# A Mamba stage on one core: one scan of 1024 columns per state, started by a small addition, second token block's sum one step later

## The chip, the cores and the metric

One core of a Trainium2 chip runs the whole program in one launch. The metric is the device time in microseconds (us) of that launch; lower is better. Engines are called as in the profile: PE (TensorE), DVE (VectorE), ACT (ScalarE), POOL (GpSimd) and SP (the queue that issues DMAs). Each engine works through its own program in order, and engines wait for one another through semaphores.

## The reference

The program computes one layer of a tower for 8 sequences. Per sequence it has 256 tokens of 256 features and one class token in front. Three parts follow one another: a state-space kernel that makes the tokens, a Mamba block, and a mixture of 8 experts with 2 experts per token. The change lies in the Mamba block, whose recurrence is this:

```python
dt = softplus(x_dbl[..., :1] @ dt_proj_w.T + dt_proj_b)
dA = jnp.exp(jnp.einsum('bld,dn->bldn', dt, A))          # A = -exp(A_log)
dBx = jnp.einsum('bld,bln,bld->bldn', dt, Bs, xc)
def step(h, inp):
    dA_t, dBx_t, C_t = inp
    h = dA_t * h + dBx_t
    y_t = jnp.einsum('bdn,bn->bd', h, C_t)
    return (h, y_t)
```

Here d runs over 512 inner channels, n over 16 states, and t over the 257 positions of a sequence. In front of the recurrence stand a normalisation, a projection, a convolution over 4 taps with SiLU, and the projections that give dt, B and C; behind it a gate with SiLU(z), the output projection, the residual, two more normalisations and the logits of the router.

## The kernel before

**Tiling.** A group is one sequence: 256 tokens (GT), which are 2 blocks (CH) of 128. The 512 channels are 4 tiles (KD) of 128 partitions. The class token is worked out once beforehand, and its state h0 (128 partitions x 4 tiles x 16 states) is where every sequence's recurrence starts. The Mamba stage runs over 8 groups and, in each, over 16 states n; such a step is one state of one group, and `it = g * NS + n` counts them.

**A step.** For state n: POOL makes `bx` (dt times x times B, tokens on partitions, L730); PE transposes its 8 tiles of 128x128 into two PSUM banks with channels on partitions (`to_channels`, L1202); ACT makes `da` = exp(dt * A) in 4 instructions (`da_of`, L841); DVE runs the recurrence in 4 scans of 256 columns, one per channel tile (`scan_of`, L1013), each with `h0` as its first value, and writes `hs`; PE transposes `hs` back to tokens on partitions, one bank for each of the two token blocks (`to_time`, L1220). The sum over the states is made block by block: block 0 always by DVE (`add_of`, L1028, into `yt`), block 1 by DVE for the states 4, 8, 12 and 15 and else by ACT, which scales the bank into `cy` (`cy_of`, L860), and POOL, which adds it (L738). State 0 is written by ACT for both blocks.

**Order.** All engines follow the same scheme (`steps`): for each n first `scan` of group g, then a share of `finish` of group g - 1 (gate, output projection, normalisations, logits), then a share of `project` of group g + 1 (normalisation to dt and dtx). The dictionary `TURNS` says at which n each share runs. Groups 1 to 6 have both shares, group 0 has only `project`, and group 7 only `finish`. In step n the engines do this for the recurrence:

- PE: `to_time` of state n - 1, then `to_channels` of state n + 1, then finish and project.
- DVE: the scans of n, then `add_of` of n - 1 (both blocks where both are DVE's).
- ACT: `da` of n + 1, then `cy` of n - 1.
- POOL: `bx` of n + 2, then the addition of n - 2.

`hs` has 2 buffers, `da` and `bx` 4 each, and the PSUM banks of the transposed `bx` two pairs. The semaphores `bt_ready`, `da_ready` and `scanned` count halves of a state (2 of the 4 channel tiles).

**Shares that matter below.** At n = 5 DVE adds the residual to the output projection (L1171) and takes its statistics (L994, L999). POOL turns these into 1/sqrt and shift (L713 to L719), ACT normalises at n = 6 (L878) and then copies the projection to `xdt` (L925). PE makes dt's product in two halves at n = 6 and 7 (`dtv`, L1268) and ACT takes each (L934, L935), the second at n = 8, where it also makes `uu` = exp(-|v|) (L942). At n = 9 POOL makes `ww` = 1 + uu (L776), DVE corrects for its rounding (L1078), POOL subtracts (L780), ACT takes the logarithm (L953), and at n = 10 DVE adds up dt (L1082). At n = 3 POOL gates the previous group (L799) and makes tap 0 of the convolution (L764), and DVE adds three taps (L1049), the other half at n = 4.

Of the kernel before, what the change touches and what calls it, by code (L numbers as in the profile page):

```python
# [23 lines left out]
P = 128  # L24
# [24 lines left out]
def vit_tower_kernel(nc, x, s4, cls, w_in, dpar, dtw_row, w_xp, w_out, ln_rows, w_g, c_fc, c_proj,  # L49
                     ident_in, tri_in, iota_in, tok_in, out):  # L50
    ctx = ExitStack()
    with ctx:
# [457 lines left out]
        with stage:  # L510
            def sa(name, shape, dt=F32):
# [27 lines left out]
            hs = sa("hs", [P, 2, KD, GT])  # L539
# [21 lines left out]
             bt_ready, da_ready, scanned, ht_ready, y0_added, y1_added, cy_ready, yp_added, merged, tu_ready, tu_dve,  # L561
# [4 lines left out]
                "bt_ready da_ready scanned ht_ready y0_added y1_added cy_ready yp_added merged tu_ready tu_dve "  # L566
# [6 lines left out]
                pool=dict(rstdp=1, tap0=(3, 4), one_u=9, rel=9, dtx=11, merge=1, gate=3, rstd2=6, h1=6, rstd3=7),  # L573
                act=dict(xn=1, ln2=6, xt=8, xnt=1, xin=(2, 4), silu=(5, 5), xd=6, dtv=(7, 8), u=8, lnw=9, dtxt=(12, 13), xtt=9, logit=10),
# [125 lines left out]
            def _(pool):  # L700
                turn = TURNS["pool"]
                g_ = nc.gpsimd
                g_.memset(xin[:, :, 0:TAPS - 1], 0.0).then_inc(edge_ready, 1)

# [45 lines left out]
                def project(g, s, n):  # L750
# [15 lines left out]
                    if n == turn["one_u"]:  # L766

                        if at_front(g):
                            pool.wait_ge(u_half, 1)
                            g_.tensor_scalar(ww[:, half(0), :], uu[:, half(0), :], 1.0, 1.0, ALU.add, ALU.mult).then_inc(one_u_half, 1)  # L770
                            pool.wait_ge(u_ready, 1)
                            g_.tensor_scalar(ww[:, half(1), :], uu[:, half(1), :], 1.0, 1.0, ALU.add, ALU.mult).then_inc(one_u_ready, 1)
                            return
# [52 lines left out]
            def _(act):  # L826
# [7 lines left out]
                def da_of(g, s, n):  # L834
# [45 lines left out]
                def project(g, s, n):  # L880
# [45 lines left out]
                    for kk in range(2):  # L926
# [10 lines left out]
                        if at_front(g):  # L937
                            act.wait_ge(absv_ready, 2 * kk + 2)
                            a(uu[:, half(kk), :], absv[:, half(kk), :], ACT.Exp, scale=-1.0).then_inc((u_half, u_ready)[kk], 1)
                    if n == turn["u"] and not at_front(g):  # L940
                        act.wait_ge(absv_ready, KD * (g + 1))
                        a(uu[:, :, :], absv[:, :, :], ACT.Exp, scale=-1.0).then_inc(u_ready, 1)  # L942
                    if n == turn["lnw"]:
                        unit("bc")
                        a(bc[:, s, :, :], P_BANK[:, 0:CH * XD].rearrange("p (c m) -> p c m", c=CH), ACT.Copy).then_inc(pu_took, 1)
                        if at_front(g):
                            act.wait_ge(one_u_half, 1)
                            a(lw[:, half(0), :], ww[:, half(0), :], ACT.Ln).then_inc(lnw_half, 1)
                            act.wait_ge(one_u_ready, 1)
                            a(lw[:, half(1), :], ww[:, half(1), :], ACT.Ln).then_inc(lnw_ready, 1)  # L950
                        else:
# [929 lines left out]
```

## Time and profile before

| | |
|---|---|
| Time, median of 3 runs | 1048.26 us |
| Lowest and highest of them | 1041.57 and 1048.49 us |
| The profiled execution's own time | 1044.49 us |
| Its span, first to last instruction | 1042.7 us |
| Mean granted TensorE clock | 0.913 of full speed |
| Busy: DVE, PE, POOL, ACT | 831.1, 765.2, 689.4, 533.1 us |

The profiled execution is one further run; 1.8 us of its time lie around its span. The Mamba stage's scans run from 151.7 to 715.8 us of it. Before it the state-space kernel and the class token are worked out, after it come the router and the experts.

### The profile page before, as it was taken

The page shows a single profiled execution, that of the slowest core. Times are in us where ns is not written, and L with a number is a line of the kernel's source. Part 1 is how long each engine was busy: PE and PEld are TensorE (multiplying, and loading weights), DVE is VectorE, ACT ScalarE, POOL GpSimd, SP SyncE. Part 2 cuts the span into 40 slices and gives each one's busy share as a digit, 9 for nine tenths or more (in the row PEclk, how much of TensorE's full clock was granted, in tenths as well). Part 3 has the DMA queues.
Part 4 walks back from the last instruction along what each step waited for, and adds up shares of the span by engine and source line. Part 5 has one row for each costly group of instructions (what it writes and reads, how often), then busy time and mean ns, then how long its engine had stood idle before and what let it go on. Part 6 is the DMA issues. An engine that isn't in the chain of part 4 may idle for free. (4 is left out here: it accounts for less than half of the span.)

```text
span 1042.7 us, 19038 instructions
## 1 busy us (share of the span) xinstructions
PE 765.2 (73%) x5998; PEld 688.6 (66%) x5998; DVE 831.1 (80%) x1424; ACT 533.1 (51%) x1189; POOL 689.4 (66%) x777
## 2 busy tenths in 40 slices
PE   0545457778777687686687787666149999999998
PEld 0545335666766576575576666565139999999998
DVE  7996239999999998998998999997786565575652
ACT  2101267766776757767567668662005443344431
POOL 4863125776976875868858769772355677787773
PEclk9999969898798998898997989987559999999999
DMA  4011101000100001001001000000213333434320
GB/s 142 1 42 38 46 1 31 1 1 21 32 2 28 26 2 47 6 1 51 2 10 40 1 10 31 2 20 1 101 53 113 124 92 114 142 86 134 112 57 28
DMA packets 36564, 46.69 MB, mean 45 GB/s; under 512 B 14118, under 2 KB 27324, under 8 KB 36226
## 3 DMA queue, kind: packets, MB, share of 16 engines
q1 hardware_dynamic: 28994, 32.94, 9.9%
q0 software_dynamic: 6912, 12.66, 4.0%
q8 instruction: 36, 0.59, 0.2%
q14 instruction: 46, 0.38, 0.1%
q10 hardware_dynamic: 576, 0.13, 0.1%
HBM read 33.57 MB, written 11.81 MB: 44 GB/s over the span
## 5 line engine op out<-in xcount | busy, mean ns | idle before, releaser
L1013 DVE TENSOR_TENSOR_SCAN hs<-da,h,bank 128x256 f32<-128x256 f32 x512 | 339.5, 724 | 11.8 <-PE bank L1202 6.8
L1220 PE MATMUL bank<-ident,hs 128*128 128x128 f32 x1024 | 158.6, 301 | 88.5 <-DVE yt L1028 85.0
L841 ACT ACTIVATE da<-dt,neg_a 128x256 f32<-128x256 f32 x512 | 216.5, 503 | 0.1
L1220 PEld LDWEIGHTS bank<-ident,hs 128*128 128x128 f32 x1024 | 127.1, 155 | 119.1 <-DVE hs L1013 90.8
L730 POOL TENSOR_SCALAR bx<-dtxt,bc 128x512 f32<-128x512 f32 x256 | 184.7, 738 | 13.9 <-ACT dtxt L958 8.6
L1202 PE MATMUL bank<-ident,bx 128*128 128x128 f32 x1024 | 150.9, 297 | 4.0 <-POOL bx L730 4.0
L1799 PE MATMUL bank<-w2s,hts 128*112 128x256 f32 x1152 | 139.3, 281 | 0.0
L1202 PEld LDWEIGHTS bank<-ident,bx 128*128 128x128 f32 x1024 | 132.6, 156 | 6.3 <-POOL bx L730 4.0
L1799 PEld LDWEIGHTS bank<-w2s,hts 128*112 128x112 f32 x1152 | 135.3, 175 | 0.1
L1784 PE MATMUL bank<-xes,w1s 128*128 128x306 f32 (+1 forms) x768 | 116.4, 312 | 5.7 <-DVE xes L1625 5.7
L1784 PEld LDWEIGHTS bank<-xes,w1s 128*128 128x128 f32 x768 | 115.0, 191 | 5.8 <-issue 5.8
L738 POOL TENSOR_TENSOR yp<-yp,cy 128x512 f32<-128x512 f32 x80 | 103.2, 1290 | 16.7 <-ACT cy L860 16.7
L1028 DVE SCALAR_TENSOR_TENSOR yt<-bank,bc,yt 128x512 f32<-128x512 f32 x152 | 108.5, 730 | 7.1 <-PE bank L1220 6.5
L1646 DVE TENSOR_TENSOR hts<-ht,hts 128x336 fp32r<-128x336 f32 (+1 forms) x128 | 75.6, 620 | 29.1 <-ACT ht L1497 28.2
L860 ACT ACTIVATE cy<-bank,bc 128x512 f32<-128x512 f32 x80 | 54.8, 685 | 68.8 <-PE bank L1220 66.7
L1496 ACT ACTIVATE hts<-bank 128x336 fp32r<-128x336 f32 (+1 forms) x128 | 56.3, 440 | 65.2 <-PE bank L1784 58.3
L1723 POOL DMA_INDIRECT out<-eo,idx x48 | 50.8, 1057 | 52.4 <-DVE eo L1657 45.9
L1657 DVE SCALAR_TENSOR_TENSOR eo<-bank,wslot,acc 112x256 f32<-112x256 f32 x48 | 22.7, 481 | 70.7 <-PE bank L1799 54.3
L1049 DVE SCALAR_TENSOR_TENSOR cv<-xin,par,cv 128x256 f32<-128x256 f32 x96 | 60.4, 668 | 17.4 <-POOL cv L764 16.2
L1710 POOL DMA_INDIRECT xr<-xt_scr,idx x48 | 51.8, 1078 | 29.0 <-issue 26.5
L1717 POOL DMA_INDIRECT acc<-out,idx x48 | 58.5, 1219 | 13.5 <-issue 13.5
L1254 PE MATMUL bank<-xnt,win 128*128 128x256 f32 x256 | 64.6, 398 | 3.1 <-ACT xin L901 1.8
(259 smaller groups left out, 1171.3 us busy)
## 6 DMA issues: line engine op xcount, KB each, us to landing
w<-in_c_fc SPq DMA_DIRECT2D x8, 1024.0 KB
w<-in_c_proj SPq DMA_DIRECT2D x8, 1024.0 KB, 6.0
k_scr<-k_sb SPq DMA_DIRECT2D x8, 256.0 KB, 2.1
x_res<-xn SPq DMA_DIRECT2D x8, 256.0 KB, 2.3
k_res<-k_in SPq DMA_DIRECT2D x8, 256.0 KB, 2.3
out<-h SPq DMA_DIRECT2D x8, 256.0 KB, 2.3
xt_scr<-xt SPq DMA_DIRECT2D x8, 256.0 KB, 2.3
k_in<-k_scr SPq DMA_DIRECT2D x60, 32.0 KB, 2.2
```

What stands on the lines that cost most here:

```text
L730: g_.tensor_scalar(bx[:, n % 4, c, :], dtxt[:, s, c, :], bc[:, s, c, n + 1:n + 2], 1.0, ALU.mult, ALU.mult).then_inc(bx_ready, 1)
L738: g_.tensor_tensor(yp[:, s, :], yp[:, s, :], cy[:, i % 2, :], ALU.add).then_inc(yp_added, 1)
L841: ins = a(da[:, n % 4, k, :], dt[:, s, k, :], ACT.Exp, scale=neg_a[:, k, n:n + 1])
L1013: ins = v.tensor_tensor_scan(hs[:, n % 2, k, :], da[:, n % 4, k, :], bank[2 * (n % 2) + k // 2][:, (k % 2) * GT:(k % 2 + 1) * GT], h0[:, k ...
L1028: v.scalar_tensor_tensor(yt[:, s, c, :], bank[4 + c][:, :], scale, yt[:, s, c, :], ALU.mult, ALU.add)\
L1049: ins = v.scalar_tensor_tensor(cv[:, k, :], xin[:, k, 1 + tap:1 + tap + GT], conv_w[:, k, tap:tap + 1], cv[:, k, :], ALU.mult, ALU.add)
L1202: last = nc.tensor.transpose(b[:, i * GT + c * P:i * GT + (c + 1) * P], bx[:, n % 4, c, k * P:(k + 1) * P], ident[:, :])
L1220: last = nc.tensor.transpose(bank[4 + c][:, k * P:(k + 1) * P], hs[:, n % 2, k, c * P:(c + 1) * P], ident[:, :])
L1254: last = mm(P_BANK[:, i * GT:(i + 1) * GT], win[:, j, cols], xnt[:, j, :], start=(j == 0), stop=(j == KL - 1))
L1646: v.tensor_tensor(hts[:, 1, f, HALVES[h]], ht[:, i % 4, 0:n], hts[:, 0, f, HALVES[h]], ALU.subtract)\
L1784: last = mm(bank[2 + i % 4][:, 0:n], w1s[:, w, j, f * P:(f + 1) * P], xes[:, x, j, HALVES[h]], start=(step == 0), stop=(step == len(produc ...
L1799: product = mm(bank[6 + m % 2][0:SLOT_P, 0:L], hts[:, x, f, m * SLOT_P:(m + 1) * SLOT_P], w2s[:, w, f, :], start=(step == 0), stop=(step = ...
```

## The change

- One scan per state. The 4 channel tiles of a state lie behind one another in `da`, in the pair of PSUM banks and in `hs`, and one scan of 1024 columns runs over them with first value 0. Column 0 of every tile of `da` is 0 (set once by POOL), so that nothing is carried from one tile to the next, and ACT's exponentials fill the columns 1 to 255.
- The first token's share of the start state is added to `bx` instead: `edge` = exp(dt_0 * A) * h0 for all states of a group (a product on POOL at n = 11, an exponential on ACT at n = 12, a product on POOL at n = 13), and before each scan a DVE addition of 128x4 elements adds it to column 0 of the 4 tiles in PSUM (`start_of`). The scan waits for it (`started`).
- `hs` has 4 buffers instead of 2; `bt_ready`, `da_ready` and `scanned` count whole states.
- On PE `to_channels` of n + 1 comes before `to_time` of n - 1.
- On DVE the addition of block 1 (states 4, 8, 12) moves from step n + 1 to step n + 2, between `start_of` and the scan.
- 1 + uu moves from POOL at n = 9 to ACT at n = 8, right behind uu; in front of the first group ACT makes uu, ww and the logarithm of each half one after the other.

```diff
-            hs = sa("hs", [P, 2, KD, GT])
+            e_in = sa("e_in", [P, KD, NS])
+            e_out = sa("e_out", [P, KD, NS])
+            edge = sa("edge", [P, 2, KD, NS])
+            hs = sa("hs", [P, 4, KD, GT])
...
-                pool=dict(rstdp=1, tap0=(3, 4), one_u=9, rel=9, dtx=11, merge=1, gate=3, rstd2=6, h1=6, rstd3=7),
+                pool=dict(rstdp=1, tap0=(3, 4), rel=9, dtx=11, edge=13, merge=1, gate=3, rstd2=6, h1=6, rstd3=7),
...
+                g_.memset(da[:, :, :, 0:1], 0.0).then_inc(da_edge, 1)
...
-                    wait(pool, bt_ready, 2 * (it - 3))
+                    wait(pool, bt_ready, it - 3)
...
-                        pool.wait_ge(u_ready, g + 1)
-                        apart(pool)
-                        g_.tensor_scalar(ww[:, :, :], uu[:, :, :], 1.0, 1.0, ALU.add, ALU.mult).then_inc(one_u_ready, 1)
...
+                        g_.tensor_tensor(e_in[:, :, :], neg_a[:, :, :], dt[:, s, :, 0:1].broadcast_to([P, KD, NS]), ALU.mult).then_inc(e_prod, 1)
+                    if n == turn["edge"]:
+
+                        pool.wait_ge(e_exp, g + 1)
+                        g_.tensor_tensor(edge[:, s, :, :], e_out[:, :, :], h0[:, :, :], ALU.mult).then_inc(e_ready, 1)
...
-                        if k % 2 == 0:
-                            wait(act, scanned, 2 * (it - 4) + k // 2 + 1)
-                        ins = a(da[:, n % 4, k, :], dt[:, s, k, :], ACT.Exp, scale=neg_a[:, k, n:n + 1])
-                        if k % 2:
-                            ins.then_inc(da_ready, 1)
+                        if k == 0:
+                            wait(act, scanned, it - 3)
+                        ins = a(da[:, n % 4, k, 1:GT], dt[:, s, k, 1:GT], ACT.Exp, scale=neg_a[:, k, n:n + 1])
+                    ins.then_inc(da_ready, 1)
...
+                        act.wait_ge(u_ready, g + 1)
+                        a(ww[:, :, :], uu[:, :, :], ACT.Copy, bias=1.0).then_inc(one_u_ready, 1)
...
+                    if n == turn["edge"]:
+                        act.wait_ge(e_prod, g + 1)
+                        a(e_out[:, :, :], e_in[:, :, :], ACT.Exp).then_inc(e_exp, 1)
...
+                def start_of(g, s, n):
+
+                    it = g * NS + n
+                    if n == 0:
+                        dve.wait_ge(e_ready, g + 1)
+                    dve.wait_ge(bt_ready, it + 1)
+                    first = bank_pair[n % 2][:, :].rearrange("p (k t) -> p k t", k=KD)[:, :, 0]
+                    v.tensor_tensor(first, first, edge[:, s, :, n], ALU.add).then_inc(started, 1)
+
                 def scan_of(g, s, n):
                     it = g * NS + n
-                    wait(dve, ht_ready, 2 * (it - 1))
...
+                    wait(dve, ht_ready, 2 * (it - 3))
+                    dve.wait_ge(da_ready, it + 1)
+                    dve.wait_ge(started, it + 1)
+                    v.tensor_tensor_scan(hs[:, n % 4, :, :].rearrange("p k t -> p (k t)"), da[:, n % 4, :, :].rearrange("p k t -> p (k t)"),
+                                         bank_pair[n % 2][:, :], 0.0, ALU.mult, ALU.add).then_inc(scanned, 1)
...
                 def scan(g, s, n, first, last):
+                    start_of(g, s, n)
+                    if n >= 2:
+                        add_of(g, s, n - 2, 1)
                     scan_of(g, s, n)
                     if n >= 1:
-                        add_of(g, s, n - 1)
+                        add_of(g, s, n - 1, 0)
                     elif not first:
-                        add_of(g - 1, 1 - s, NS - 1)
+                        add_of(g - 1, 1 - s, NS - 1, 0)
+                        add_of(g - 1, 1 - s, NS - 1, 1)
+                    if n == NS - 1:
+                        add_of(g, s, n - 1, 1)
...
-                    for kk in range(2):
-                        b = bank[2 * (n % 2) + kk]
-                        wait(pe, scanned, 2 * (it - 2) + kk + 1)
...
+                    wait(pe, scanned, it - 1)
+                    for k in range(KD):
+                        for c in range(CH):
+                            last = nc.tensor.transpose(bank_pair[n % 2][:, k * GT + c * P:k * GT + (c + 1) * P],
+                                                       bx[:, n % 4, c, k * P:(k + 1) * P], ident[:, :])
+                    last.then_inc(bt_ready, 1)
...
                 def scan(g, s, n, first, last):
+                    if n < NS - 1:
+                        to_channels(g, s, n + 1)
+                    elif not last:
+                        to_channels(g + 1, 1 - s, 0)
                     if n >= 1:
                         to_time(g, s, n - 1)
                     elif not first:
                         to_time(g - 1, 1 - s, NS - 1)
-                    if n < NS - 1:
-                        to_channels(g, s, n + 1)
-                    elif not last:
-                        to_channels(g + 1, 1 - s, 0)
```

## Rows read from the trace of the kernel before

**Rows 1.** Page, part 2: busy tenths of DVE in 40 slices of 26 us each.

```profile
DVE  7996239999999998998998999997786565575652
```

**Rows 2.** Groups of DVE instructions by form: busy, mean ns, idle before them.

```profile
L1013 DVE TENSOR_TENSOR_SCAN hs<-da,h,bank 128x256 f32<-128x256 f32 x512 | 339.5, 724 | 11.8 <-PE bank L1202 6.8 <-issue 1.8 <-ACT da L841 1.4
L1028 DVE SCALAR_TENSOR_TENSOR yt<-bank,bc,yt 128x512 f32<-128x512 f32 x152 | 108.5, 730 | 7.1 <-PE bank L1220 6.5
...
L1078 DVE SCALAR_TENSOR_TENSOR absv<-ww,uu 128x1024 f32<-128x1024 f32 x7 | 8.6, 1223 | 8.6 <-POOL ww L776 8.6
...
L1552 DVE TENSOR_TENSOR_SCAN before<-within,entry 128x400 f32<-128x400 f32 x1 | 1.0, 990 | 0.0
...
L1617 DVE TENSOR_TENSOR wsum<-wsum,bank 128x48 f32<-128x48 f32 x1 | 0.2, 204 | 0.0
```

**Rows 3.** One line, L1078, seven times: duration ns min/median/max, first and last start.

```profile
L1078 DVE SCALAR_TENSOR_TENSOR absv<-ww,uu x7: 1208/1225/1227, 195.7 to 635.3; 128x1024 f32<-128x1024 f32 x7
```

**Rows 4.** Timeline of DVE, a plain state of group 2: start, length, engine, line.

```profile
350.18 2.65 DVE L1013 TENSOR_TENSOR_SCAN hs<-da,h,bank 128x256 f32<-128x256 f32 x4
352.75 0.72 DVE L1028 SCALAR_TENSOR_TENSOR yt<-bank,bc,yt 128x512 f32<-128x512 f32 x1
353.39 2.65 DVE L1013 TENSOR_TENSOR_SCAN hs<-da,h,bank 128x256 f32<-128x256 f32 x4
```

**Rows 5.** Timeline of DVE in group 2, states 5 to 9.

```profile
323.59 0.25 DVE L999 BATCH_NORM_AGGREGATE mv<-st 128x2 f32<-128x6 f32 x2 [0.15 <-DVE st L994]
...
330.32 0.75 DVE L1028 SCALAR_TENSOR_TENSOR yt<-bank,bc,yt 128x512 f32<-128x512 f32 x1 [0.62 <-PE bank L1220]
...
332.47 2.66 DVE L1013 TENSOR_TENSOR_SCAN hs<-da,h,bank 128x256 f32<-128x256 f32 x4 [0.34 <-issue]
335.20 0.75 DVE L1028 SCALAR_TENSOR_TENSOR yt<-bank,bc,yt 128x512 f32<-128x512 f32 x1
...
341.47 1.23 DVE L1078 SCALAR_TENSOR_TENSOR absv<-ww,uu 128x1024 f32<-128x1024 f32 x1 [1.43 <-POOL ww L776]
```

**Rows 6.** Timeline of PE in the same stretch.

```profile
327.17 2.07 PE L1268 MATMUL bank<-xdt,dtw 1*128 1x256 f32 x4 [3.53 <-ACT xdt L925]
329.17 1.97 PE L1220 MATMUL bank<-ident,hs 128*128 128x128 f32 x8
330.93 1.92 PE L1202 MATMUL bank<-ident,bx 128*128 128x128 f32 x8
333.45 1.13 PE L1268 MATMUL bank<-xdt,dtw 1*128 1x256 f32 x4 [0.60 <-ACT relv L935]
334.50 1.10 PE L1220 MATMUL bank<-ident,hs 128*128 128x128 f32 x8
```

**Rows 7.** Timeline of POOL and ACT in the same stretch.

```profile
325.22 0.50 POOL L719 TENSOR_SCALAR shift<-mv,rstd 128x1 f32<-128x1 f32 x2 [0.20 <-POOL rstd L715]
325.76 1.09 ACT L878 ACTIVATE o<-o,shift,rstd 128x256 f32<-128x256 f32 x2 [2.19 <-POOL shift L719]
...
326.76 0.36 ACT L925 ACTIVATE xdt<-bank 33x256 f32<-33x256 f32 x1
...
331.25 0.69 ACT L860 ACTIVATE cy<-bank,bc 128x512 f32<-128x512 f32 x1 [2.54 <-PE bank L1220]
...
335.72 0.69 ACT L860 ACTIVATE cy<-bank,bc 128x512 f32<-128x512 f32 x1 [0.74 <-PE bank L1220]
...
338.71 1.07 ACT L942 ACTIVATE uu<-absv 128x1024 f32<-128x1024 f32 x1
```

**Rows 8.** A stretch: us; PE, PEld, DVE, ACT, POOL busy; granted clock; DMA share, GB/s.

```profile
326.00:329.20 3.20, 2.03 (x5) 1.19 (x5) 3.20 (x6) 2.71 (x7) 2.19 (x2) 0.50 0.00 0
```

**Rows 9.** Timeline at state 3 of the same group: DVE's wait for POOL.

```profile
307.25 4.50 DVE L1049 SCALAR_TENSOR_TENSOR cv<-xin,par,cv 128x256 f32<-128x256 f32 x6 [0.35 <-POOL cv L764]
```

**Rows 10.** Timeline of DVE ahead of the first group.

```profile
140.62 0.69 DVE L1067 TENSOR_TENSOR dt<-lw,relv 128x512 f32<-128x512 f32 x1 [2.40 <-ACT lw L948]
...
151.68 0.75 DVE L1013 TENSOR_TENSOR_SCAN hs<-da,h,bank 128x256 f32<-128x256 f32 x1 [6.79 <-PE bank L1202]
```

More of the change, by code:

```diff
@@ L939, in project @@
                             a(uu[:, half(kk), :], absv[:, half(kk), :], ACT.Exp, scale=-1.0).then_inc((u_half, u_ready)[kk], 1)
+                            act.wait_ge((u_half, u_ready)[kk], 1)
+                            a(ww[:, half(kk), :], uu[:, half(kk), :], ACT.Copy, bias=1.0).then_inc((one_u_half, one_u_ready)[kk], 1)
+                            act.wait_ge((one_u_half, one_u_ready)[kk], 1)
+                            a(lw[:, half(kk), :], ww[:, half(kk), :], ACT.Ln).then_inc((lnw_half, lnw_ready)[kk], 1)
                     if n == turn["u"] and not at_front(g):
@@ L945, in project @@
                         a(bc[:, s, :, :], P_BANK[:, 0:CH * XD].rearrange("p (c m) -> p c m", c=CH), ACT.Copy).then_inc(pu_took, 1)
[L946 to L951, printed above, removed]
+                        if not at_front(g):
                             act.wait_ge(one_u_ready, g + 1)
                             a(lw[:, :, :], ww[:, :, :], ACT.Ln).then_inc(lnw_ready, 1)
+                    if n == turn["edge"]:
+                        act.wait_ge(e_prod, g + 1)
+                        a(e_out[:, :, :], e_in[:, :, :], ACT.Exp).then_inc(e_exp, 1)
                     for c in range(2):
@@ L1019, in add_of @@
-                def add_of(g, s, n):
-                    it = g * NS + n
-                    for c in range(CH):
-                        if n == 0 or (c == 1 and n in APART):
-                            continue
-                        dve.wait_ge(ht_ready, 2 * it + c + 1)
-                        scale = bc[:, s, c, n + 1 + NS:n + 2 + NS]
-                        done = (y0_added, y1_added)[c]
-                        dve.wait_ge(done, it if c == 0 else NY1 * g + added_before(n))
-                        v.scalar_tensor_tensor(yt[:, s, c, :], bank[4 + c][:, :], scale, yt[:, s, c, :], ALU.mult, ALU.add)\
-                            .then_inc(done, 1)
+                    wait(dve, ht_ready, 2 * (it - 3))
@@ new lines, in scan_of, with add_of @@
+                    dve.wait_ge(da_ready, it + 1)
+                    dve.wait_ge(started, it + 1)
+                    v.tensor_tensor_scan(hs[:, n % 4, :, :].rearrange("p k t -> p (k t)"), da[:, n % 4, :, :].rearrange("p k t -> p (k t)"),
+                                         bank_pair[n % 2][:, :], 0.0, ALU.mult, ALU.add).then_inc(scanned, 1)
+                def add_of(g, s, n, c):
+                    it = g * NS + n
+                    if n == 0 or (c == 1 and n in APART):
+                        return
+                    dve.wait_ge(ht_ready, 2 * it + c + 1)
+                    scale = bc[:, s, c, n + 1 + NS:n + 2 + NS]
+                    done = (y0_added, y1_added)[c]
+                    dve.wait_ge(done, it if c == 0 else NY1 * g + added_before(n))
+                    v.scalar_tensor_tensor(yt[:, s, c, :], bank[4 + c][:, :], scale, yt[:, s, c, :], ALU.mult, ALU.add)\
+                        .then_inc(done, 1)
@@ L1182, in flush @@
                 def flush(g, s, front):
-                    if not front:
-                        add_of(g, s, NS - 1)
+                    if front:
+                        dve.wait_ge(da_edge, 1)
+                    else:
+                        for c in range(CH):
+                            add_of(g, s, NS - 1, c)
                 steps(dve, scan, project, finish, flush)
@@ L1219, in to_time @@
                         for k in range(KD):
[L1220 removed]
+                            last = nc.tensor.transpose(bank[4 + c][:, k * P:(k + 1) * P], hs[:, n % 4, k, c * P:(c + 1) * P], ident[:, :])
                         last.then_inc(ht_ready, 1)
                 def scan(g, s, n, first, last):
+                    if n < NS - 1:
+                        to_channels(g, s, n + 1)
+                    elif not last:
+                        to_channels(g + 1, 1 - s, 0)
                     if n >= 1:
```

32 lines of the change are left out of this document (5 added, 27 removed).

## The prediction

> **What bounds the kernel now.** I read the busy tenths of the page first. DVE shows 9 from 160 us to 680 us almost without a break, which is the Mamba stage [rows 1]. Next come DVE's groups by form. The 512 scans are busy for 339.5 us, and all their waits together are 11.8 us, of which 6.8 stand once at the front; the 152 additions waited 7.1 us in all, and L1078 8.6 us [rows 2]. So DVE works through the stage, and in most states it waits for nobody. One line occurs once per group, L1078, seven times from 195.7 to 635.3 us: a middle group lasts (635.3 - 195.7) / 6 = 73.3 us [rows 3].
>
> A plain state in the timeline shows what it consists of: scans at 350.18, addition at 352.75, next scans at 353.39. That is 2.57 us for four scans, 0.64 for one addition, 3.21 together [rows 4]. The four scans last 2.65 from first start to last end and one lasts 0.724 on average [rows 2], so they start (2.65 - 0.72) / 3 = 0.64 us apart: an instruction begins some 0.08 us ahead of its forerunner's end.
>
> Last I looked for states in which DVE does wait, since a cheaper scan is worth nothing there. They are few, and come in every middle group at the same places: before the first convolution half (0.35 us in this group, for POOL [rows 9]), and in states 5 to 9. There a chain through all engines ends in waits of 0.62, 0.34 and 1.43 us [rows 5]. It runs like this: DVE's statistics end at 323.84; POOL's shift ends at 325.72; ACT normalises at 325.76 and makes `xdt` at 326.76 [rows 7]; PE multiplies at 327.17, transposes `hs` at 329.17 [rows 6]; DVE adds at 330.32 [rows 5]; ACT takes `cy` at 331.25 [rows 7]; PE's second product is at 333.45, its next transposes of `hs` at 334.50 [rows 6]; ACT takes `cy` at 335.72 and makes `uu` at 338.71 [rows 7]; POOL makes `ww`, and DVE goes on at 341.47 [rows 5]. From 323.84 to 341.47 it lasts 17.63 us. PE runs through its first part at the lower clock, 0.50 of full speed, that is 1.2 GHz, after 3.53 us of idleness [rows 6, 8]: its first two lots of eight transposes take 1.97 and 1.92 us, a later one 1.10 [rows 6].
>
> **A plain state after the change.** The scan. Duration of an addition of 512 columns is 0.73 [rows 2], and of one of 1024 (L1078) 1.22: 0.49 for 512 columns, so 0.49 per half thousand and about 0.22 fixed. The scan of 256 columns with 0.724 then has 0.51 in its columns, or 2.0 ns for each, and one of 1024 lasts 4 x 0.51 + 0.22 = 2.26; less the overlap of 0.08 it holds DVE for 2.18. A line through the two lengths of scan in the trace (256: 0.724, 400: 0.990 [rows 2]) gives 0.724 + 768 x 1.85 ns = 2.14, or 2.06 held. The other end is 2.57, nothing gained. I take 2.21, near the first, because the 400-column scan reads no PSUM.
>
> The small addition. None of 4 columns with PSUM on both sides is in the trace. The nearest takes 0.204 for 48 columns with one operand in PSUM [rows 2]; 44 columns fewer at 1 ns make it 0.16 to 0.17. The scan waits for its end: a dependent pair on DVE shows 0.15 us of idleness (L999 behind L994), and 0.34 where a scan followed the short L999, without a releaser, so by its own waits' handling [rows 5]. The pair costs 0.17 + 0.15 = 0.32; bounds are 0.09 (no idleness at all, 0.17 less the overlap) and 0.20 + 0.34 = 0.54.
>
> So scan and addition take 2.21 + 0.32 = 2.53 against 2.57: 0.04 us gained per state, with ends of +0.4 and -0.5. Where the moved addition of block 1 stands between them (states 6, 10, 14), the small one costs only its 0.09, since its result is long there: 2.57 - 0.09 - 2.21 = 0.27 gained. DVE's other work stays.
>
> The Trainium skill, page "VectorE: DVE Perf Modes", section "The DRAIN you can't avoid", says otherwise of such a pair: the next instruction starts only once the pipe is empty anyway, and a semaphore after each costs nothing extra. By that rule the small addition would cost 0.09 everywhere and a plain state would gain 0.27 instead of 0.04. The trace does not agree: without a wait instructions overlap by 0.08, with one there are 0.15 between them.
>
> **The chain in states 5 to 9.** Here three edits meet, and they lengthen it. I count from the end of the statistics at n = 5 (323.84 before), at durations and distances of rows 5 to 7.
>
> - The addition of block 1 of state 4 now comes behind the small addition of state 6: it starts at 0.1 and ends at 0.8. `to_time` of state 5 waits for it before its second half, 0.5 us of PE: 1.5. ACT takes `cy` of state 5 at 1.6 and is done at 2.3 (0.69), and only then reaches the normalisation, which POOL's shift would have allowed at 1.9. It starts at 2.2.
> - `xdt` follows 1.0 later (3.2), PE's product 0.4 later (3.6), and PE is free for the next 2.0 later (5.6). Now `to_channels` comes first and takes 1.76 at the lower clock: `to_time` of state 6 starts at 7.4. DVE's addition starts 1.15 after it, at 8.5. Before it stood at 330.32 - 323.84 = 6.5. DVE, which arrives at about 6.2, waits 2.3 instead of 0.6.
> - `cy` of state 6 follows `to_time` by 2.1 (9.45), the second product `cy` by 2.2 (11.65), the transposes by 1.05 (12.7), and again `to_channels` goes first, for 0.9: `to_time` of 7 at 13.6, `cy` 1.2 later (14.8), `uu` 3.0 later (17.8).
> - `ww` on ACT starts 1.1 after `uu` and takes 1.1: 20.1. Before L1078 stood at 17.6. POOL's copy of `ww`, for which DVE waited 1.43, was late by POOL's other work; ACT saves some 0.5 of that, and it is in this sum.
>
> The chain is 20.1 - 17.6 = 2.5 us longer. The two moved additions (state 4 out of, state 8 into the part behind the chain) cancel. Cover for the rest: `da` of state 10 is made from 20.1 to 21.8, and its scan starts at about 22.0; e_in, e_out and `edge` lie in stretches in which ACT and POOL wait for dt's transposes, two states ahead of use; I cost them, the memset and the two more `hs` buffers at 0.
>
> **The sum.** In a middle group 11 states lie outside the chain and outside state 3, where POOL's gate and tap 0 set the time and nothing is gained: 9 x 0.04 + 2 x 0.27 (states 10 and 14) = 0.9. Middle group: +2.5 - 0.9 = +1.6, and six of them +9.6. Group 0 has no normalisation in its chain; I estimate +1.5 for the two reorderings, less 0.9: +0.6. Group 7 has no projection and so no such chain: 13 x 0.04 + 3 x 0.27 = -1.3. Ahead of the first group ACT no longer leaves DVE waiting 2.40 for the first logarithm [rows 10], at most 1.5 of which reaches the end of the second half's work; against it the first scan began when half its transposes were there [rows 10], and now needs all (4 more at 1.97 / 8 [rows 6], 1.0) and the small addition 0.3. I take 0, with ends of -1.5 and +1.3.
>
> Total +9 us, on the profiled execution's 1044.5: 1053.5. On the median of 1048.3 it would be 1057.2; the runs shown lie 7 us apart, and I forecast 1054.0. A measurement of this kernel can tell about 1% (10 us) from no change, so this lies within or just over that bound.
>
> **Rivals.** (a) PE keeps its full clock in the chain. For: the moved half of `to_time` breaks the 3.53 us of idleness. Against: PE still idles from about 1.5 to 3.6 and just before. Then the product takes 1.1, `to_channels` 0.9, and `ww` is there at about 17.8: chain +0.2. Per middle group -0.7; 6 x -0.7 - 0.9 (group 0) - 1.3 = -6, or 1038.
>
> (b) The small addition is cheap, as in the skill's rule, or the scan's columns are (2.06 held). In some 93 plain or nearly plain states (11 x 7 + 16) the first is worth 0.23 in 76 of them, -17; the second 0.15 x 93 = -14. Against +9 that is 1036 to 1040. Rows on idleness between dependent instructions speak against the first, fixed costs in PSUM operands against the second.
>
> (c) The small addition is dear, and I name this as the slow side: the place is the gap between it and the scan, the price 0.54 instead of 0.32, the deciding point is that from 0.36 up a plain state loses. Then each of the 76 states costs 0.22 more, +17: 1070. For: 0.34 between L999 and a scan. Against: there a short instruction had left DVE's sequencer no time, while here the waits for `da` and `hs` can be handled during the addition in front.
>
> (d) The long scan holds DVE as long as the four did (2.57): 93 x 0.36 = +33, or 1087. Only a per-tile cost inside the instruction could do that; nothing speaks for it.
>
> **Chances.** Forecast 0.45 (of it 0.28 within 1%, 0.17 slower by more); (a) 0.17 (0.10 within, 0.07 faster by more than 1%, since the gains outside may be larger too); (b) 0.20 (0.14 faster, 0.06 within); (c) 0.15 and (d) 0.03, slower. Faster 0.21, within 1% 0.44, slower 0.35. The range of the likeliest case is 1046 to 1062; with (a), (b) and most of (c) it is 1034 to 1070.
>
> **What would show it.** Right: 128 scans of about 2.3 us; 128 additions of 128x4 at 0.16 to 0.20 us; DVE states of about 3.2 us outside the chain; in every middle group a wait of about 2 us before L1028's successor at state 6, released by PE, one of 1 to 2 us at state 7, and one of about 2 us before the successor of L1078, released now by ACT; groups of 74.9 us by that line. Wrong: scans far from 2.3 us or gaps of over 0.25 us in front of them; a granted clock that stays at 1.00 in states 6 and 7, with no wait for PE; L1078's successor no later behind the statistics than 17.6 us; the first scan more than 1.5 us from 151.7.

## The result, and the profile after

| | before | changed |
|---|---|---|
| Median | 1048.22 us (1041.57 to 1048.49) | 1065.96 us (1064.08 to 1069.51) |
| Profiled span | 1042.7 us | 1062.8 us |
| Ratio, with its 95% interval | | 1.0205 (1.017 to 1.0241) |

The change makes the kernel 2% slower (18 us by the medians, 20 by the profiled spans), where +9 was forecast. Groups of DVE instructions by form, for the changed kernel: busy, mean ns, idle before them and who ended it. L1021 is the long scan, L1014 the small addition in front of it, L1032 the addition to the sum over the states, and L1088 the correction of `ww`, which was L1078 before.

```profile
L1021 DVE TENSOR_TENSOR_SCAN hs<-da,bank 128x1024 f32<-128x1024 f32 x128 | 292.4, 2284 | 13.6
L1032 DVE SCALAR_TENSOR_TENSOR yt<-bank,bc,yt 128x512 f32<-128x512 f32 x152 | 110.9, 734 | 39.8 <-PE bank L1230 39.2 <-issue 0.2
...
L1014 DVE TENSOR_TENSOR bank<-bank,edge 128x4 f32<-128x4 f32 x128 | 20.2, 158 | 10.8 <-PE bank L1212 9.1 <-issue 1.7
L1088 DVE SCALAR_TENSOR_TENSOR absv<-ww,uu 128x1024 f32<-128x1024 f32 x7 | 8.6, 1225 | 14.0 <-ACT ww L945 14.0
```

The scans took what was expected of them: busy 292.4 us instead of 339.5 [rows 2]. The small additions and the idleness behind them (20.2 + 13.6, the latter with no releaser in the row; the scan waits there for the addition on its own engine) take most of that back. What is new is the first entry after them: the additions of the sums waited 39.8 us instead of 7.1, nearly all for PE's transposes back to time, and L1088 14.0 instead of 8.6 [rows 2].

A plain state, DVE's timeline:

```profile
357.50 0.16 DVE L1014 TENSOR_TENSOR bank<-bank,edge 128x4 f32<-128x4 f32 x1
357.79 2.29 DVE L1021 TENSOR_TENSOR_SCAN hs<-da,bank 128x1024 f32<-128x1024 f32 x1
359.99 0.73 DVE L1032 SCALAR_TENSOR_TENSOR yt<-bank,bc,yt 128x512 f32<-128x512 f32 x1
360.64 0.16 DVE L1014 TENSOR_TENSOR bank<-bank,edge 128x4 f32<-128x4 f32 x1
```

It lasts 3.14 us (357.50 to 360.64) instead of 3.21 [rows 4]: 0.29 from the small addition to the scan, 2.20 for the scan, 0.65 for the sum.

The chain of states 5 to 9, DVE's timeline in group 2 of the changed kernel:

```profile
326.59 0.25 DVE L1000 BATCH_NORM_AGGREGATE mv<-st 128x2 f32<-128x6 f32 x2 [0.16 <-DVE st L995]
326.75 0.15 DVE L1014 TENSOR_TENSOR bank<-bank,edge 128x4 f32<-128x4 f32 x1
326.90 0.75 DVE L1032 SCALAR_TENSOR_TENSOR yt<-bank,bc,yt 128x512 f32<-128x512 f32 x1
...
335.32 0.75 DVE L1032 SCALAR_TENSOR_TENSOR yt<-bank,bc,yt 128x512 f32<-128x512 f32 x1 [2.33 <-PE bank L1230]
...
342.39 0.75 DVE L1032 SCALAR_TENSOR_TENSOR yt<-bank,bc,yt 128x512 f32<-128x512 f32 x1 [2.77 <-PE bank L1230]
...
348.37 1.23 DVE L1088 SCALAR_TENSOR_TENSOR absv<-ww,uu 128x1024 f32<-128x1024 f32 x1 [2.08 <-ACT ww L945]
```

PE's timeline beside it, with L1212 the transposes to channels, L1230 those back to time, and L1278 dt's product:

```profile
327.71 0.66 PE L1230 MATMUL bank<-ident,hs 128*128 128x128 f32 x4 [1.15 <-DVE yt L1032]
330.46 2.07 PE L1278 MATMUL bank<-xdt,dtw 1*128 1x256 f32 x4 [2.10 <-ACT xdt L922]
332.46 1.97 PE L1212 MATMUL bank<-ident,bx 128*128 128x128 f32 x8
334.22 1.89 PE L1230 MATMUL bank<-ident,hs 128*128 128x128 f32 x8
338.42 1.18 PE L1278 MATMUL bank<-xdt,dtw 1*128 1x256 f32 x4 [2.31 <-ACT relv L932]
339.54 1.97 PE L1212 MATMUL bank<-ident,bx 128*128 128x128 f32 x8
341.30 1.77 PE L1230 MATMUL bank<-ident,hs 128*128 128x128 f32 x8
```

And ACT's:

```profile
328.48 0.69 ACT L857 ACTIVATE cy<-bank,bc 128x512 f32<-128x512 f32 x1 [2.41 <-PE bank L1230]
329.07 1.08 ACT L875 ACTIVATE o<-o,shift,rstd 128x256 f32<-128x256 f32 x2
...
343.18 0.69 ACT L857 ACTIVATE cy<-bank,bc 128x512 f32<-128x512 f32 x1 [3.23 <-PE bank L1230]
...
346.17 1.07 ACT L943 ACTIVATE uu<-absv 128x1024 f32<-128x1024 f32 x1
347.28 1.06 ACT L945 ACTIVATE ww<-uu 128x1024 f32<-128x1024 f32 x1
```

The statistics end at 326.84 and L1088 starts at 348.37: 21.53 us instead of 17.63 [rows 5]. In the six groups in which it runs this chain lasts 21.0 to 21.6 us, 21.3 on average; before it lasted 17.6 in each. Behind both products of PE stand the eight transposes to channels, and only then those for which DVE and ACT wait. In this group they run at half speed both times. The windows show the clock fall a second time (us; busy of PE, PEld, DVE, ACT, POOL; granted clock; DMA):

```profile
336.00:338.00 2.00, 0.11 (x1) 0.00 (x0) 1.71 (x7) 1.77 (x5) 1.33 (x3) 1.00 0.13 47
...
339.50:341.00 1.50, 1.50 (x8) 1.47 (x8) 0.12 (x1) 0.45 (x2) 1.50 (x3) 0.50 0.20 44
```

PE had been at 1.00 (2.4 GHz) while it stood still from 336 to 338, and fell to 0.50 (1.2 GHz) after that idleness, when it had work again. Before, the second product and what followed ran at full clock [rows 6]. The other groups differ in where the clock falls: in two of the six middle groups the first product took 1.13 us, at full clock, and the second 2.07 us, and there the second wait for PE is 3.7 us instead of 2.5 to 2.8.

The seven starts of L1088, the answer to [rows 3]:

```profile
L1088 DVE SCALAR_TENSOR_TENSOR absv<-ww,uu x7: 1224/1225/1226, 198.0 to 655.3; 128x1024 f32<-128x1024 f32 x7
```

A middle group lasts (655.3 - 198.0) / 6 = 76.2 us instead of 73.3. The six make 17.7 us of the 20.1 by which the span is longer. 2.3 us arise up to the first of them, 0.1 behind the last (407.4 before, 407.5 after). One further place takes part now and then, in step n = 2: a wait for PE of 1.66 us in group 3, and one of 2.54 in group 0, which is the first row here. Group 0 also waits at n = 8, the second row:

```profile
162.39 0.75 DVE L1032 SCALAR_TENSOR_TENSOR yt<-bank,bc,yt 128x512 f32<-128x512 f32 x1 [2.54 <-PE bank L1230]
...
192.96 0.75 DVE L1032 SCALAR_TENSOR_TENSOR yt<-bank,bc,yt 128x512 f32<-128x512 f32 x1 [1.71 <-PE bank L1230]
```

### The profile page after: what moved, and what is told of

Its sections match the earlier page's. It is cut to its first block and busy times, and to the rows that moved or that the text cites. A ratio compares the mean times of both kernels' runs of the same rounds, so it can differ in the third digit from the quotient of the medians.

```text
span 1062.8 us, 18497 instructions
## 1 busy us (share of the span) xinstructions
PE 770.7 (73%) x5998; PEld 697.6 (66%) x5998; DVE 803.7 (76%) x1168; ACT 541.7 (51%) x1206; POOL 683.1 (64%) x785
## 5 line engine op out<-in xcount | busy, mean ns | idle before, releaser
L1021 DVE TENSOR_TENSOR_SCAN hs<-da,bank 128x1024 f32<-128x1024 f32 x128 | 292.4, 2284 | 13.6
L839 ACT ACTIVATE da<-dt,neg_a 128x255 f32<-128x255 f32 x512 | 215.7, 499 | 0.1
L1212 PE MATMUL bank<-ident,bx 128*128 128x128 f32 x1024 | 160.2, 308 | 63.8 <-DVE hs L1021 35.1
L1212 PEld LDWEIGHTS bank<-ident,bx 128*128 128x128 f32 x1024 | 132.2, 159 | 89.5 <-POOL bx L734 48.8
L1230 PE MATMUL bank<-ident,hs 128*128 128x128 f32 x1024 | 157.7, 302 | 28.1 <-DVE yt L1032 28.1
L1230 PEld LDWEIGHTS bank<-ident,hs 128*128 128x128 f32 x1024 | 137.0, 159 | 31.8 <-DVE yt L1032 27.0
L1032 DVE SCALAR_TENSOR_TENSOR yt<-bank,bc,yt 128x512 f32<-128x512 f32 x152 | 110.9, 734 | 39.8 <-PE bank L1230 39.2
```

The source lines that it names most:

```text
L839: ins = a(da[:, n % 4, k, 1:GT], dt[:, s, k, 1:GT], ACT.Exp, scale=neg_a[:, k, n:n + 1])
L1021: v.tensor_tensor_scan(hs[:, n % 4, :, :].rearrange("p k t -> p (k t)"), da[:, n % 4, :, :].rearrange("p k t -> p (k t)"), bank_pair[n % 2 ...
L1032: v.scalar_tensor_tensor(yt[:, s, c, :], bank[4 + c][:, :], scale, yt[:, s, c, :], ALU.mult, ALU.add)\
L1212: last = nc.tensor.transpose(bank_pair[n % 2][:, k * GT + c * P:k * GT + (c + 1) * P], bx[:, n % 4, c, k * P:(k + 1) * P], ident[:, :])
L1230: last = nc.tensor.transpose(bank[4 + c][:, k * P:(k + 1) * P], hs[:, n % 4, k, c * P:(c + 1) * P], ident[:, :])
```

## The experiments

Twelve kernels ran. Times are medians; ratios are to the kernel before on the same chip, with their 95% intervals. Five parts of the change are told apart: PE's order, the later addition of block 1, 1 + uu on ACT, the small addition and the `hs` buffers. The long scan was never run with all the rest as before, nor 1 + uu on ACT in the kernel before. Edits are to the changed kernel where nothing else is said.

**PE's old order (e1).**

```diff
                 def scan(g, s, n, first, last):
-                    if n < NS - 1:
-                        to_channels(g, s, n + 1)
-                    elif not last:
-                        to_channels(g + 1, 1 - s, 0)
                     if n >= 1:
                         to_time(g, s, n - 1)
                     elif not first:
                         to_time(g - 1, 1 - s, NS - 1)
+                    if n < NS - 1:
+                        to_channels(g, s, n + 1)
+                    elif not last:
+                        to_channels(g + 1, 1 - s, 0)
```

> The changed kernel with PE's old order in each state: to_time of n - 1, then to_channels of n + 1. Theory 1 (PE's new order costs, because to_channels stands twice in front of the transposes for which DVE, ACT and all that follows wait in states 6 and 7): the two DVE waits of 2.3 and 2.8 us in a middle group go down to under 1.2 together, groups last 73 to 74 us, and the time is 1040 to 1048 us. Rival 2 (the addition of block 1 one step later does it, by holding up to_time's second half and ACT): only some us come back, 1058 to 1066 us. Rival 3 (the long scan with its small addition is what costs): no change from 1066 us.

1026.43 us, ratio 0.9829 (0.9804 to 0.9853): 39.5 us faster than the changed kernel, and 1.7% faster than the one before. Theory 1 has the place right and the size too small: 1040 to 1048 us was expected, and a middle group lasts 71.5 us, not 73 to 74. The waits of the sums have all but gone, and the chain lasts 16.4 us on average (L1032's entry by form, and L1088's):

```profile
L1032 DVE SCALAR_TENSOR_TENSOR yt<-bank,bc,yt 128x512 f32<-128x512 f32 x152 | 110.2, 730 | 2.5 <-PE bank L1230 2.1 <-issue 0.2
...
L1088 DVE SCALAR_TENSOR_TENSOR absv<-ww,uu 128x1024 f32<-128x1024 f32 x7 | 10.4, 1493 | 8.0 <-ACT ww L945 7.9
```

PE's timeline in the same states of group 2 shows why it is more than the swapped lots:

```profile
318.46 0.66 PE L1230 MATMUL bank<-ident,hs 128*128 128x128 f32 x4 [1.89 <-DVE yt L1032]
318.95 1.04 PE L1212 MATMUL bank<-ident,bx 128*128 128x128 f32 x8
321.21 1.13 PE L1278 MATMUL bank<-xdt,dtw 1*128 1x256 f32 x4 [1.23 <-ACT xdt L922]
322.27 1.09 PE L1230 MATMUL bank<-ident,hs 128*128 128x128 f32 x8
```

The second half of `to_time` waits for the moved addition, and `to_channels` now runs behind it, in what was PE's idle time: only 1.23 us of idleness are left ahead of the product, and the product (1.13 instead of 2.07) and the transposes (1.09 instead of 1.97) run at full clock. Old order and later addition keep the clock up together: all 14 products of groups 0 to 6 took 1.12 or 1.13 us in this trace. With the old order alone (e3, below) the idle time stays in one piece and the product slow, and eight of the 14 took 1.96 or 2.07 us:

```profile
323.52 2.07 PE L1275 MATMUL bank<-xdt,dtw 1*128 1x256 f32 x4 [3.53 <-ACT xdt L922]
```

One thing is slower in e1, and why was not looked into: L1088 itself takes 1.49 to 1.58 us in six of its seven instances, instead of 1.23.

**The later addition of block 1 taken back, alone (e2) and with the old order (e3).**

```diff
                     start_of(g, s, n)
-                    if n >= 2:
-                        add_of(g, s, n - 2, 1)
                     scan_of(g, s, n)
                     if n >= 1:
                         add_of(g, s, n - 1, 0)
+                        add_of(g, s, n - 1, 1)
...
-                    if n == NS - 1:
-                        add_of(g, s, n - 1, 1)
```

> The changed kernel with the addition of block 1 back in step n + 1, behind block 0's. Theory 1: the normalisation on ACT comes 0.4 us earlier in six groups, and three states per group lose the cover of the small addition (0.2 us each): 1062 to 1070 us. Rival 2: 1040 to 1050 us. Rival 3: no change from 1066 us.

> Both of these put back; what stays of the change is the long scan, its small addition, four hs buffers and 1 + uu on ACT. Theory 1: plain states last 3.13 instead of 3.21 us, some 76 times, and the wait for ww is 0.5 to 1.4 us shorter in seven groups: 1035 to 1044 us, faster than the kernel before. Rival 2: the same as with the addition back alone, 1040 to 1050 us. Rival 3: 1060 us or more.

e2: 1076.2 us, 1.0306 (1.0277 to 1.0335), 10 us slower than the changed kernel, outside every expectation. Rival 2 falls, and so does my own account that the later addition costs the chain 0.4 us a group: it gains. Its sums waited still longer:

```profile
L1032 DVE SCALAR_TENSOR_TENSOR yt<-bank,bc,yt 128x512 f32<-128x512 f32 x152 | 109.1, 734 | 46.9 <-PE bank L1227 46.6
```

e3: 1036.87 us, 0.9928 (0.9902 to 0.9955). That is within what theory 1 gave. So the long scan, with its small addition and ACT's copy, is faster than the four scans, by 8.5 us, and rival 3 falls; how the 8.5 divide between scan and copy is not shown. Against e1 it is 10 us slower: the later addition is worth 10 us in either order of PE.

**PE's new order in the kernel before (e4).** The edit is that of e1, the other way round, on the kernel before.

> The kernel before with PE's new order alone. Theory 1: the loss appears without the rest of the change, 2.5 to 3.5 us in each of seven groups: 1062 to 1072 us. Rivals 2 and 3: at most 3 us over the kernel before.

1082.49 us, 1.0361 (1.0334 to 1.0388): 37 us slower, where 1062 to 1072 was the most that I expected. The order costs as much without anything else of the change. The chain lasts 20.9 us on average, 3.3 more than before, but a middle group 79.1, 5.8 more: here too a good part of the cost lies outside the chain. L1028, against 7.1 us of waiting in [rows 2]:

```profile
L1028 DVE SCALAR_TENSOR_TENSOR yt<-bank,bc,yt 128x512 f32<-128x512 f32 x152 | 109.2, 736 | 45.2 <-PE bank L1220 45.1
```

**The old order at two states only (e9).**

```diff
                 def scan(g, s, n, first, last):
+                    if n in (7, 8):
+                        to_time(g, s, n - 1)
+                        to_channels(g, s, n + 1)
+                        return
```

> The changed kernel with PE's old order at n = 7 and 8 alone; at the other 14 states to_channels stays first. Theory 1a (the new order costs at the two places where the chain from DVE's statistics to ww crosses PE): nearly all of the 39.5 us comes back, 1026 to 1036 us. Theory 1b (it costs everywhere, by many small waits): at most a third comes back, 1052 to 1064 us.

1044.11 us (single runs 1036 to 1054), 0.9958 (0.9913 to 1.0004): 22 of the 39.5 us come back. Neither form of the theory holds as put. The two places carry a little over half, as near as the spread of its runs lets one say. Its trace shows where the rest lies. The chain takes 17.6 us on average against 16.4 in e1, with a slow first product in four of the six groups, which makes 7 us in six groups. And the sums wait for PE 8 us in all in step n = 2 (groups 0, 1, 2 and 6) and right behind it, where e1 waits 0.4. Against 17.7 us between the spans of the two profiled executions this is most of it; no run put the order back at those places alone.

**Keeping PE busy in its idle time (e6).** In n = 6 and 7, for groups that are projected beside a scan:

```diff
+            FILL = {6: 16, 7: 16}
...
+                    if n in FILL and not at_front(g):
+                        wait(pe, tu_dve, NTD * (g - 1))
+                        for _ in range(FILL[n]):
+                            nc.tensor.transpose(T_BANK[:, 0:P], ident[:, :], ident[:, :])
```

> The changed kernel with 16 transposes of the identity into an idle PSUM bank, which nobody reads, on PE ahead of each half of dt's product (n = 6 and 7), 2 us at full clock. Theory 2 (a good part of the loss is PE's lower clock in states 6 to 8, which the new order brings on by leaving PE idle ahead of both products): the granted clock stays at 1.00 there, the second lot of cold transposes goes, and 2 to 3 us per middle group come back, 1044 to 1056 us. Rival (the order alone, whatever the clock): no gain, 1062 to 1070 us.

1041.52 us (1036 to 1051), 0.9958 (0.9924 to 0.9992): 24 us faster than the changed kernel, by adding useless work, and 2.5 us beyond the 1044 that theory 2 gave as its best. The profiled execution is its fastest, at 1035.93. DVE's timeline, PE's, and one window of group 3:

```profile
393.73 0.25 DVE L1001 BATCH_NORM_AGGREGATE mv<-st 128x2 f32<-128x6 f32 x2 [0.16 <-DVE st L996]
...
411.30 1.23 DVE L1089 SCALAR_TENSOR_TENSOR absv<-ww,uu 128x1024 f32<-128x1024 f32 x1 [1.81 <-ACT ww L946]
```

```profile
395.37 1.91 PE L1276 MATMUL bank<-ident 128*128 128x128 f32 x16
397.64 1.13 PE L1283 MATMUL bank<-xdt,dtw 1*128 1x256 f32 x4 [0.35 <-ACT xdt L923]
398.69 1.09 PE L1213 MATMUL bank<-ident,bx 128*128 128x128 f32 x8
```

```profile
395.00:405.00 10.00, 9.08 (x69) 7.82 (x70) 9.07 (x11) 7.25 (x17) 7.92 (x11) 1.00 0.07 26
```

The clock stays at 1.00, and the chain lasts 411.30 - 393.98 = 17.3 us, as in all six groups of this trace, instead of 21.3 on average, with the new order still in place. With the old order, also at full clock, it lasts 16.4 (e1). So well over half of the loss is not that `to_channels` goes first, but that it goes first at half speed. The Trainium skill, "TensorE: Matmul & The Clock Gate", Part 1, describes a gate that sets PE's clock by how busy PE has been recently; the two levels in these rows, and their coming and going with the filling, agree with that.

**The same filling where the clock is up already (e8), and in the kernel before (e12).** 24 transposes each at n = 6, on e1 and on the kernel before.

> The changed kernel with PE's old order in all states and 24 transposes of the identity ahead of the first half of dt's product (n = 6). Theory 2: the clock is already full there in this kernel, as its trace shows 1.12 us for the product and 1.09 for eight transposes; the added ones hold the product up by about 2 us: 1035 to 1045 us, slower than 1026.4. Rival (low clock still costs): 1018 to 1026 us.

> The kernel before with 24 transposes of the identity on PE ahead of the first half of dt's product. Theory 2 (clock): there PE idles 3.5 us and then works at half speed through the product and 16 transposes; kept at full clock, DVE's wait of 0.62 and the 0.34 behind it go and ww comes up to 1.5 us earlier: 1034 to 1042 us. Rival (PE's order alone counts): within 3 us of 1046.5 or slower.

e8: 1035.59 us, 0.9879 (0.9845 to 0.9914), 9 us slower than e1, as expected: there the filling only stands in the way. PE's product comes 1.73 us behind `xdt` (326.50 on ACT):

```profile
325.52 2.78 PE L1276 MATMUL bank<-ident 128*128 128x128 f32 x24
328.23 1.13 PE L1283 MATMUL bank<-xdt,dtw 1*128 1x256 f32 x4
```

e12: 1046.07 us, 1.0009 (0.9991 to 1.0027). My expectation of 1034 to 1042 was missed. DVE's waits for PE shrank and came back one link later, at POOL:

```profile
L1029 DVE SCALAR_TENSOR_TENSOR yt<-bank,bc,yt 128x512 f32<-128x512 f32 x152 | 108.5, 731 | 4.3 <-PE bank L1221 4.2
...
L1079 DVE SCALAR_TENSOR_TENSOR absv<-ww,uu 128x1024 f32<-128x1024 f32 x7 | 8.6, 1224 | 12.1 <-POOL ww L777 12.1
```

7.1 became 4.3, and 8.6 became 12.1 [rows 2]. In the kernel before POOL sets the end of the chain: it starts `ww` right behind its own addition L738, in the middle groups some 0.6 us after `uu` is there (339.78 and 340.37 in group 2). In e12 `uu` is there earlier, POOL is not, the 0.6 becomes 1.5 or 1.6, and the chain lasts 17.6 us as before. A shorter way through PE gives nothing.

**The later addition in the kernel before (e11).**

```diff
+                    if n >= 2:
+                        add_of(g, s, n - 2, (1,))
                     scan_of(g, s, n)
                     if n >= 1:
-                        add_of(g, s, n - 1)
+                        add_of(g, s, n - 1, (0,))
```

> The kernel before with the addition of block 1 of states 4, 8 and 12 one step later, ahead of the scans, and nothing else. Theory 3 (the later addition shortens the way from the scan's end to DVE's statistics at n = 5 and splits PE's idle time in state 6, so that its clock stays up, also without the long scan): 6 to 12 us faster than before, 1034 to 1041 us. Rival (it pays only because it hides the small addition): within 3 us of 1046.5.

1045.7 us, 1.0019 (1.0001 to 1.0036): no gain, where I expected 6 to 12 us. PE's part of the theory came true: in group 2 its idle time is cut in two and the product takes 1.13 us, as in e1. But again the wait moved to POOL's `ww`, 15.7 us, and the chain lasts 17.8:

```profile
L1080 DVE SCALAR_TENSOR_TENSOR absv<-ww,uu 128x1024 f32<-128x1024 f32 x7 | 8.6, 1225 | 15.7 <-POOL ww L776 15.7
```

The rival's reason (that it pays only by hiding the small addition) is not shown by this either. It can hide at most 0.2 us in three states of a group, and e1 against e3 is 10 us.

**1 + uu back on POOL (e10),** on e1, for groups 1 to 7:

```diff
-                        act.wait_ge(u_ready, g + 1)
-                        a(ww[:, :, :], uu[:, :, :], ACT.Copy, bias=1.0).then_inc(one_u_ready, 1)
...
                     if n == turn["rel"] and not at_front(g):
+                        pool.wait_ge(u_ready, g + 1)
+                        apart(pool)
+                        g_.tensor_scalar(ww[:, :, :], uu[:, :, :], 1.0, 1.0, ALU.add, ALU.mult).then_inc(one_u_ready, 1)
```

> The changed kernel with PE's old order in all states, and 1 + uu back on POOL at n = 9 for all groups but the first. If ACT's copy saves what the prediction took (0.5 us in each of six groups): 1028 to 1031 us against 1026.4. If the wait for ww ends with POOL's backlog and not with uu: over 1031 us. If neither matters: within 2 us of 1026.4.

1035.69 us, 0.9909 (0.9873 to 0.9945): 9 us slower than e1, as the second expectation had it. The chain lasts 17.9 us instead of 16.4. POOL reaches `ww` late, behind its own queue. In this group `uu` ends at 334.03, and `ww` starts 1.6 us later:

```profile
334.38 1.28 POOL L742 TENSOR_TENSOR yp<-yp,cy 128x512 f32<-128x512 f32 x1
335.62 1.06 POOL L773 TENSOR_SCALAR ww<-uu 128x1024 f32<-128x1024 f32 x1
...
336.71 1.23 DVE L1088 SCALAR_TENSOR_TENSOR absv<-ww,uu 128x1024 f32<-128x1024 f32 x1 [2.26 <-POOL ww L773]
```

**Without the small addition (e7),** on e1; the sequences then start from 0:

```diff
-                    v.tensor_tensor(first, first, edge[:, s, :, n], ALU.add).then_inc(started, 1)
+                    dve.sem_inc(started, 1)
```

> The changed kernel with PE's old order in all states, and without the small addition, so that every sequence starts from state 0 instead of h0 (its output differs for that). Against 1026.4 us with it: if the pair costs 0.28 us (0.15 for itself, 0.13 between it and the scan) in each state that DVE bounds, some 76 states plus 17 at 0.08, it gains 15 to 25 us, 1002 to 1012 us. Rival (the stage is bound by the chain and by POOL as soon as DVE is a little faster): under 8 us, 1018 us or more.

1018.3 us, 0.9713 (0.9679 to 0.9746): 8 us faster than e1, where I expected 15 to 25; the rival, with under 8, is at its edge. A plain state is 2.84 us instead of 3.14, so the pair's price of 0.29 to 0.30 is as read:

```profile
341.16 2.27 DVE L1021 TENSOR_TENSOR_SCAN hs<-da,bank 128x1024 f32<-128x1024 f32 x1
343.35 0.72 DVE L1032 SCALAR_TENSOR_TENSOR yt<-bank,bc,yt 128x512 f32<-128x512 f32 x1
344.00 2.27 DVE L1021 TENSOR_TENSOR_SCAN hs<-da,bank 128x1024 f32<-128x1024 f32 x1
```

But 0.29 in the 76 states where nothing covers the pair would be 22 us, and 8 arrive. The chain lasts 16.6 us, no shorter than in e1, and the rest turns into waits. Ahead of the first scan both kernels wait some 8 us. Apart from that, e7's scans wait 17.6 us, where e1's small additions waited 6.5, and its sums 7.5 instead of 2.5:

```profile
L1021 DVE TENSOR_TENSOR_SCAN hs<-da,bank 128x1024 f32<-128x1024 f32 x128 | 291.6, 2279 | 25.6 <-DVEq L1014 23.7 <-issue 1.1
```

**Two hs buffers (e13),** on e1, with `n % 2` and a wait for `to_time` of n - 2.

> The changed kernel with PE's old order in all states and two hs buffers instead of four. With two, the scan of n waits for to_time of n - 2, which PE finishes before the scan of n - 1 ends: within 2 us of 1026.4. If the buffers carry a part of the gain: 1030 us or more.

1028.08 us, 0.9868 (0.9819 to 0.9918): within 2 us of e1. The extra buffers carry nothing that can be measured.

## Why the prediction was right and wrong

The median came out at 1065.96 us, against 1054 forecast, inside the range of 1034 to 1070 but beyond the 1046 to 1062 of the likeliest case. I had put 0.44 on a time within 1% and 0.35 on a slower one, and it was slower. The direction and the place were right; the size was half of the measured one.

**DVE as the bound, and a plain state: right.** 3.17 us was forecast (2.53 + 0.64), 3.14 measured. The scan holds DVE for 2.20 (forecast 2.21), the small addition with its gap for 0.29 (forecast 0.32); the second scan-length row [rows 2] would have given 2.06. The split of an instruction into columns and a fixed part was loose: 0.73 - 0.49 is 0.24, not 0.22, and the two lengths of scan, 0.722 and 2.284 us, give 0.20. It changed nothing that matters. 0.13 us lie between the addition's end and its scan, 13.6 us in all. The Trainium skill, "VectorE: DVE Perf Modes", "The DRAIN you can't avoid", says of copies in a row that a semaphore after each costs nothing extra. Carried over to a pair of which the second waits for the first, that does not fit the 0.13 us here. The overlap of 0.08 without a wait is no contradiction to the section, though the prediction took it for one, as the section adds that an operation that is not held starts earlier. Rivals (c) and (d) are out, since the pair costs less than 0.36 and the scan holds DVE for 2.20, and so are both halves of (b).

**The chain, up to the second product: right link by link in group 2.** Counted from the end of the statistics: first transposes back to time at 7.4 forecast and 334.22 - 326.84 = 7.4 measured; DVE's sum at 8.5 and 8.5; second product at 11.65 and 11.6; transposes behind it at 12.7 and 12.7. In groups 1 and 4 the first product ran at full clock, as rival (a) has it, so that agreement is in part owed to the group that was read; but there the second product already ran at half speed, and the chain was 21.0 us long all the same.

**The step that failed: "and again `to_channels` goes first, for 0.9".** It took 1.76 (339.54 to 341.30), at half speed. I had carried over the full clock that this stretch had before, though the change left PE idle for 2.31 us ahead of the second product instead of 0.60 [rows 6]. From there the chain is late: `cy` of state 7 at 16.3 (forecast 14.8), `ww`'s successor at 21.5 (20.1). The term of +2.5 us per middle group measured +3.9 in this group and +3.7 on average. e6, which leaves the order and lifts the clock, shortens the chain to 17.3; rival (a) had put 17.8 on that case. The rival named the right mechanism but only in the favourable direction. I did not ask whether the clock could fall once more.

**Outside the chain: right.** -0.9 per group was forecast, 76.2 - 73.3 - 3.7 = -0.8 measured. Together that is +2.9 per middle group instead of +1.6, six times: 8 of the 11 us that are missing on the span.

**Groups 0 and 7: too low.** For them and the front together I had 0.6 - 1.3 + 0 = -0.7. Measured is +2.3 up to the first L1088 and +0.1 behind the last. The first scan stood where it was forecast (151.60, before 151.68). Behind it group 0 waited for PE, 2.54 us in step 2 and 1.71 in step 8, and 1.00 for `ww`, where I had estimated 1.5 for everything. I had looked for the cost of the new order in one chain; e9 shows that more than a third of it lies outside steps 7 and 8.

**The later addition: wrong in sign.** I charged it with holding up ACT's normalisation, which it does (329.07, 2.23 behind the statistics, as forecast). But e2 and e3 show it worth 10 us beside the long scan. With PE's old order the gain lies in the chain: it lasts 17.8 us on average in e3 and 16.4 in e1, and a middle group 72.9 and 71.5. PE's idle time, in one piece in e3 and in two in e1, and the clock that goes with it are what differs there. With the new order the chain hardly differs (21.5 in e2, 21.3 in the changed kernel), and the groups last 78.1 and 76.2 us: there the gain lies outside the chain, and by which wait stays open.

**1 + uu on ACT: right for the kernel before, and no constant.** I gave it 0.5 us a group. There POOL started `ww` some 0.6 us behind `uu`, ACT starts it 0.04 behind. But POOL's delay depends on when `uu` comes. Where the chain is as long as in the changed kernel, POOL is waiting already: in e4 it starts `ww` 0.2 us behind `uu`, so in the forecast's own chain the copy was worth less than the 0.5. Where the chain is short the delay is 1.5 or 1.6 us (e10, e11, e12), and e10 shows the copy worth 9 us in all on e1. I costed each edit against the kernel before, in which POOL and PE end the chain almost together. There the later addition alone (e11) and a full clock alone (e12) are worth nothing. Without the later addition (e3) or without the copy (e10) the kernel with the old order gains 8.5 us, with both 19 (e1).

## What to carry to other kernels

When two lots of work are swapped on an engine, ask for every state which of them somebody is waiting for, above all behind a wait where the engine is late (the swap cost 37 to 40 us here, and the rest of the change gains 19). Where TensorE has gaps in a chain, redo the clock for every stretch whose gaps the change moves, instead of carrying over the one that the trace shows. Where a chain passes several engines, try edits together with the suspect one left out, as one alone only gains up to the next engine in line.

## What was not expected

Sixteen useless transposes ahead of each of two products made a program 24 us faster (1065.96 to 1041.52), and 24 of them made a similar one 9 us slower (1026.43 to 1035.59): the granted clock in that stretch was low in the first without them, and high in the second. The addition of 4 columns in PSUM took 0.149 to 0.171 us in all its 128 executions, with four elements that lie 1 KB apart in two banks.
